# Transposing h on VectorE in 32x32 blocks instead of on TensorE

## The diff under test

VectorE transposes h, each 32x32 block by itself. So that the blocks come out in the right partitions, h is loaded with columns 0 to 127 on partitions 0 to 31, columns 128 to 255 on partitions 32 to 63, and so on; a whole group is loaded by four transfers. After the transpose partition 32q + j holds column 128q + 32k + j of piece k, and W1's rows are loaded in the same order. TensorE's transposes and their two PSUM banks are gone; ScalarE's cast and VectorE's subtraction read the transposed tile `ht_f` from SBUF. The turn of a tile is placed one tile ahead, and the order of loads in SyncE's queue is changed. Omitted here: a hunk that only merges two declarations into one line.

```diff
@@ -21,6 +21,9 @@
     n_nodes, d = x.shape
     n_edges = src.shape[0]
     kb_n = d // P
+    side = 32
+    quads = P // side
+    assert kb_n == quads
     gw = TPG * P
     last = n_nodes // gw
     last_tiles = -(-(n_nodes - last * gw) // P)
@@ -94,7 +97,11 @@
         b1_col = sb("b1_col", [P, kb_n], F32)
         b2_rows = sb("b2_rows", [P, d], F32)
         x_rows = [[sb(f"x_rows{a}{i}", [P, d], F32) for i in range(TPG)] for a in range(2)]
-        h_rows = [[sb(f"h_rows{a}{i}", [P, d], F32) for i in range(TPG)] for a in range(2)]
+        h_quads = [sb(f"h_quads{a}", [P, TPG * quads, P], F32) for a in range(2)]
+        ht_f = [sb(f"ht_f{i}", [P, d], F32) for i in range(2)]
         ht_hi = [sb(f"ht_hi{a}", [P, kb_n, gw], F32R) for a in range(2)]
         ht_lo = [sb(f"ht_lo{a}", [P, kb_n, gw], F32R) for a in range(2)]
         relu_f = [sb(f"relu_f{i}", [P, gw], F32) for i in range(2)]
@@ -135,7 +141,7 @@
         one_off, one_nbr = sb("one_off", [sorted_rows, 1], F32), nbr[0][0:sorted_rows, :]
         banks = [ctx.enter_context(nc.psum_tensor(f"bank{i}", [P, d], F32)) for i in range(8)]
-        ht_ps, l1_ps, l2_ps, count_ps = banks[0:2], banks[2:4], banks[4:6], banks[6]
+        l1_ps, l2_ps, count_ps = banks[0:2], banks[2:4], banks[4]
         w_in = sems("w_in", 2)
         consts_in = sem("consts_in")
@@ -153,8 +159,8 @@
         redone, one_ready, one_step, one_in, one_added, one_moved = (
             sem("redone"), sem("one_ready"), sem("one_step"), sem("one_in"), sem("one_added"), sem("one_moved"))
         x_in = [sems(f"x_in{a}", TPG) for a in range(2)]
-        h_in = [sems(f"h_in{a}", TPG) for a in range(2)]
-        ht_done, ht_hi_done, ht_lo_done = sem("ht_done"), sem("ht_hi_done"), sem("ht_lo_done")
+        h_in = sems("h_in", 2)
+        turned, ht_hi_done, ht_lo_done = sem("turned"), sem("ht_hi_done"), sem("ht_lo_done")
         l1_done, relu_done = sem("l1_done"), sem("relu_done")
         r_hi_done, r_lo_done = sem("r_hi_done"), sem("r_lo_done")
         l2_done, xb_done, y_done = sem("l2_done"), sem("xb_done"), sem("y_done")
@@ -244,8 +250,10 @@
             load_block(sp, 0, first_edges_in)
             for q in range(len(pieces_of(0))):
                 copy_piece(sp, 0, q, first_copied)
-            for n, w in enumerate((w1, w2)):
-                sp.dma_start(w_stage[n], w.rearrange("(k p) n -> p k n", p=P)).then_inc(w_in[n], 16)
+            for q in range(quads):
+                sp.dma_start(w_stage[0][q * side:(q + 1) * side],
+                             w1[q * P:(q + 1) * P, :].rearrange("(k j) n -> j k n", j=side)).then_inc(w_in[0], 16)
+            sp.dma_start(w_stage[1], w2.rearrange("(k p) n -> p k n", p=P)).then_inc(w_in[1], 16)
             sp.dma_start(b1_col[:], b1.rearrange("(k p) -> p k", p=P),
                          allow_slow_non_contiguous=True).then_inc(consts_in, 16)
             sp.dma_start(b2_rows[:], b2.rearrange("(o n) -> o n", o=1).to_broadcast([P, d])
@@ -257,27 +265,31 @@
                     wait(sp, y_done, count(tile) - 2 * TPG)
                     sp.dma_start(x_rows[c % 2][i][:], x[rows_of(tile), :]).then_inc(x_in[c % 2][i], 16)
-            def load_h(c, i):
-                tile = ((0, c), i)
-                if exists(tile):
+            def load_h(c):
+                group = (0, c)
+                if group_exists(group):
                     sp.wait_ge(order_known, 1)
                     s = block_of_group(c)
                     sp.wait_ge(summed, 16 * (col_at[s] + cols_of[s]))
-                    wait(sp, ht_done, count(tile) - 2 * TPG)
-                    first = (last_base if c == last else gw * (last - 1 - c)) + i * P - low_at[s]
-                    sp.dma_start(h_rows[c % 2][i][:], h_dram[s][first:first + P, :]).then_inc(h_in[c % 2][i], 16)
-
-            for load in (load_x, load_h):
-                for c in range(2):
-                    for i in range(TPG):
-                        load(c, i)
-            for c in range(-1, last):
+                    wait(sp, turned, TPG * (c - 1))
+                    first = (last_base if c == last else gw * (last - 1 - c)) - low_at[s]
+                    n = width(group)
+                    for q in range(quads):
+                        sp.dma_start(h_quads[c % 2][q * side:(q + 1) * side, 0:n // side, :],
+                                     h_dram[s][first:first + n, q * P:(q + 1) * P].rearrange("(b r) c -> r b c", r=side)
+                                     ).then_inc(h_in[c % 2], 16)
+            for c in range(2):
                 for i in range(TPG):
-                    load_h(c + 3, i)
-                    before = tile_of((0, c + 1), i - 1)
-                    if before[0][1] >= 2:
-                        load_x(before[0][1], before[1])
-            load_x(last, TPG - 1)
+                    load_x(c, i)
+            for c in range(4):
+                load_h(c)
+            for c in range(2, last + 1):
+                load_x(c, 0)
+                load_x(c, 1)
+                load_h(c + 2)
+                load_x(c, 2)
+                load_x(c, 3)
         @block.gpsimd
         def _(pool):
@@ -420,7 +432,7 @@
             for n, part in same_rows:
                 act.dma_start(dst_after[0:n - 1, part], edge_dst[1:n, part]).then_inc(after_in, 16)
             for n, hi in enumerate((w1_hi, w2_hi)):
-                act.wait_ge(w_in[n], 16)
+                act.wait_ge(w_in[n], 16 * (quads if n == 0 else 1))
                 nc.scalar.copy(hi[:], w_stage[n]).then_inc(w_hi_done, 1)
             act.wait_ge(consts_in, 32)
             act.wait_ge(eps_set, 1)
@@ -432,9 +444,9 @@
                     block_no = count((group, i))
                     tile = tile_of(plus(group, 1), i)
                     if exists(tile):
-                        act.wait_ge(ht_done, count(tile))
+                        act.wait_ge(turned, count(tile))
                         nc.scalar.copy(ht_hi[1 - half][:, :, i * P:(i + 1) * P],
-                                       ht_ps[i % 2][:].rearrange("p (k n) -> p k n", n=P)).then_inc(ht_hi_done, 1)
+                                       ht_f[i % 2][:].rearrange("p (k n) -> p k n", n=P)).then_inc(ht_hi_done, 1)
                     tile = tile_of(plus(group, -1), i - 2)
                     if exists(tile):
                         normalise(tile)
@@ -548,12 +560,15 @@
                     if exists(tile):
                         dve.wait_ge(ht_hi_done, count(tile))
                         V.tensor_tensor(ht_lo[1 - half][:, :, i * P:(i + 1) * P],
-                                        ht_ps[i % 2][:].rearrange("p (k n) -> p k n", n=P),
+                                        ht_f[i % 2][:].rearrange("p (k n) -> p k n", n=P),
                                         ht_hi[1 - half][:, :, i * P:(i + 1) * P].bitcast(F32), ALU.subtract
                                         ).then_inc(ht_lo_done, 1)
                     tile = tile_of(plus(group, -1), i - 1)
                     if exists(tile):
                         residual(tile)
+                    tile = tile_of(plus(group, 1), i + 1)
+                    if exists(tile):
+                        turn(tile)
                     tile = tile_of(group, i)
                     if exists(tile):
                         dve.wait_ge(x_in[half][i], 16 * visits(group))
@@ -567,6 +582,14 @@
                         dve.wait_ge(r_hi_done, count((group, i)))
                         V.tensor_tensor(r_lo[half][:, i, 0:n], relu_f[i % 2][:, 0:n],
                                         r_hi[half][:, i, 0:n].bitcast(F32), ALU.subtract).then_inc(r_lo_done, 1)
+            def turn(tile):
+                group, i = tile
+                dve.wait_ge(h_in[group[1] % 2], 16 * quads * visits(group))
+                wait(dve, ht_hi_done, count(tile) - 2)
+                V.transpose(ht_f[i % 2][:].rearrange("p (k b r) -> p b k r", k=kb_n, r=side),
+                            h_quads[group[1] % 2][:, i * quads:(i + 1) * quads, :]
+                            .rearrange("p b (k c) -> p b k c", c=side)).then_inc(turned, 1)
             def residual(tile):
                 group, i = tile
@@ -588,6 +611,7 @@
                 V.tensor_scalar(neg_mean[i][:], mean_var[i][:, 0:1], rstd[i][:], -1.0, ALU.mult, ALU.mult
                                 ).then_inc(neg_mean_done, 1)
+            turn(((0, 0), 0))
             over_groups(dve, group_dve)
         @block.tensor
@@ -596,17 +620,7 @@
             pe.wait_ge(faults_done, 1)
             nc.tensor.matmul(count_ps[0:1, 0:1], faults_sum[:], ones[:], start=True, stop=True
                              ).then_inc(faults_counted, 1)
-            pe.wait_ge(step_dve, 3)
             assert gw * last == sum(groups_in) * gw
-
-            def transpose(tile):
-                group, i = tile
-                rows = h_rows[group[1] % 2][i]
-                pe.wait_ge(h_in[group[1] % 2][i], 16 * visits(group))
-                wait(pe, ht_lo_done, count(tile) - 2)
```

(9 more changed lines are left out.)

## The program it belongs to

```python
def reference(x, src, dst, W1, b1, W2, b2):
    agg = segment_sum(x[src], dst, num_segments=50000)
    h = x + agg
    y = relu(h @ W1 + b1) @ W2 + b2
    return layernorm(x + y, axis=-1)
```

## Baseline

| what | value |
|---|---|
| time, median of 3 runs | 2487.51 us (2486.78 to 2488.55) |
| the profiled execution's own time | 2485.04 us |
| its span | 2483.4 us |
| PE busy | 2371.0 us (95%) |
| PEld busy (weight loads, beside PE) | 1923.5 us (77%) |
| DVE busy | 1472.1 us (59%) |
| ACT busy | 1104.6 us (44%) |
| POOL busy | 942.2 us (38%) |
| chain that ended last: PE | 95%, of which the transposes (L608) 7% |
| chain that ended last: DMA | 4% |
| DMA packets | 237820, 529.91 MB |
| h loads | 391 issues of 256 KB, median 2.9 us to landing |

### One profiled run, no edit

The page is one execution under the profiler, slowest core; times in us unless marked ns, Lnnn a source line. Parts: engine busy times, 40 slices in busy tenths (PEclk is TensorE's granted clock), DMA queues, the critical chain, the costliest instruction groups (busy, mean ns, idle before and its releaser), DMA issues.

```text
span 2483.4 us, 36576 instructions
## 1 busy us (share of the span) xinstructions
PE 2371.0 (95%) x10962; PEld 1923.5 (77%) x10962; DVE 1472.1 (59%) x3192; ACT 1104.6 (44%) x1961; POOL 942.2 (38%) x851
## 2 busy tenths in 40 slices
PE   0398999999999999999999999999999999999999
PEld 0287888888888888888888888888888888888887
DVE  2155666666666666666666666666666666666665
ACT  1143444444444444444444444444444444444444
POOL 4555554555444444444455555555554000000000
PEclk9699999999999999999999999999999999999999
DMA  9999999999989889899766666666665444444432
GB/s 286 279 344 331 345 345 332 321 337 338 327 237 234 225 227 226 225 227 232 199 162 168 168 165 163 168 168 162 165 168 159 127 135 131 127 131 133 129 110 79
DMA packets 237820, 529.91 MB, mean 213 GB/s; under 512 B 40164, under 2 KB 40660, under 8 KB 234652
## 3 DMA queue, kind: packets, MB, share of 16 engines
q0 software_dynamic: 64688, 216.43, 34.2%
q1 hardware_dynamic: 114752, 210.20, 27.3%
q10 hardware_dynamic: 58348, 102.96, 12.1%
HBM read 368.55 MB, written 263.16 MB: 254 GB/s over the span
## 4 chain that ended last, share of the span: by engine, by line
PE 95%; DMA 4%; issue 1%; POOL 0%; SPq 0%; DVE 0%; ACT 0%; POOLq 0%; DVEq 0%
PE bank L633 44%; PE bank L620 44%; PE bank L608 7%; DMA h_block<-nbr,row_in 3%; DMA h_block<-in_x_dram 1%; DMA h_rows<-h_block 0%; SPq L240 0%; POOL h_block L302 0%; POOL nbr L294 0%; POOL h_block L240 0%; ACT o_mem L459 0%; SPq L232 0%; DVE bn_parts L579 0%; DVE y_mem L576 0%; ACT std L452 0%
## 5 line engine op out<-in xcount | busy, mean ns | idle before, releaser
L302 POOL DMA_INDIRECT h_block<-nbr,row_in x327 | 509.4, 1558 | 864.0 <-DMA h_block<-nbr,row_in 801.2
L620 PE MATMUL bank<-ht_hi,w_hi 128*128 128x512 f32 x1568 | 653.1, 417 | 0.6 <-DVE ht_lo L550 0.6
L633 PE MATMUL bank<-w_hi,r_hi 128*128 128x512 f32 x1564 | 620.2, 397 | 7.4 <-issue 7.4
L620 PE MATMUL bank<-ht_lo,w_hi 128*128 128x512 f32 x1568 | 621.6, 396 | 0.0
L633 PE MATMUL bank<-w_lo,r_hi 128*128 128x512 f32 x1564 | 619.6, 396 | 0.0
L633 PE MATMUL bank<-w_hi,r_lo 128*128 128x512 f32 x1564 | 619.2, 396 | 0.0
L620 PE MATMUL bank<-ht_hi,w_lo 128*128 128x512 f32 x1568 | 618.5, 394 | 0.0
L550 DVE TENSOR_TENSOR ht_lo<-bank,ht_hi 128x512 fp32r<-128x512 f32 x391 | 270.5, 692 | 520.1 <-ACT ht_hi L436 520.1
L436 ACT CAST ht_hi<-bank 128x512 fp32r<-128x512 f32 x391 | 229.5, 587 | 698.9 <-PE bank L608 698.9
L444 ACT ACTIVATE relu_f<-bank,b_col 128x512 f32<-128x512 f32 x392 | 269.5, 688 | 606.4 <-PE bank L620 605.7
L294 POOL DMA_INDIRECT nbr<-in_x_dram,edge_src x327 | 331.4, 1013 | 102.2 <-issue 99.3
(11 more groups left out here) (42 smaller groups left out, 1227.2 us busy)
## 6 DMA issues: line engine op xcount, KB each, us to landing
x_rows<-in_x_dram SPq DMA_DIRECT2D x391, 256.0 KB, 4.0
h_rows<-h_block SPq DMA_DIRECT2D x391, 256.0 KB, 2.9
out_dram<-o_mem ACTq DMA_DIRECT2D x390, 256.0 KB, 3.8
h_block<-in_x_dram POOLq DMA_DIRECT2D x190, 512.0 KB, 7.3
nbr<-in_x_dram,edge_src POOLq DMA_INDIRECT x327, 4.5
h_block<-nbr,row_in POOLq DMA_INDIRECT x327, 5.2
h_block<-in_x_dram SPq DMA_DIRECT2D x5, 512.0 KB, 6.8
y_mem<-in_L_gnn_W_dram SPq DMA_DIRECT2D x1, 1024.0 KB, 13.3
```

What stands on the lines that cost most here:

```text
L302: pool.indirect_dma_start(h_dram[s], bass.IndirectOffsetOnAxis(ap=row_in[0:n, j:j + 1], axis=0), nbr[j % n_nbr][0:n, :], None, compute_op= ...
L620: ins = nc.tensor.matmul(l1_ps[f % 2][:, 0:n], w[:, k, f * P:(f + 1) * P], h[:, k, 0:n], start=(t == 0 and k == 0), stop=(t == 2 and k == ...
L633: ins = nc.tensor.matmul(l2_ps[i % 2][:], r[:, k, i * P:(i + 1) * P], w[:, k, :], start=(t == 0 and k == 0), stop=(t == 2 and k == kb_n - 1))
```

## Expected

The prediction took the kernel to be bound by TensorE: 2487.5 us, less 168 us for the removed transposes, plus 8 us for the start, gives 2327 us, with a range of 2310 to 2375 us.

## Timing with the edit

New time over old: 0.9437, so faster.

The changed kernel took 2348.82 us (median of 4 runs, 2330.68 to 2360.74) against 2487.15 us of the kernel before (4 runs, 2486.31 to 2488.55). The ratio is 0.9437, with a 95% interval of 0.9376 to 0.9498. The change gained 138 us, and the time now moves by 30 us from run to run, where the kernel before moved by 2 us (and by 9 us over the seven runs beside the first experiments).

The account below looks back on a forecast made before the run.

Parts of the forecast that it names:

- Four transposes cost TensorE 0.43 us a tile, 168 us in all: TensorE's steady part: removing a tile's four transposes saves 0.43 us on each of 391 tiles, 168 us less.
- VectorE has room, with 0.6 to 1.2 us for a transpose: VectorE, beside TensorE: the added block transpose makes 4.3 to 4.9 us in a tile of 5.6, so it should fit.
- The start costs 5 to 12 us, since the first turn waits for a whole group: After block 1: the first turn waits for a group of four tiles, ahead of other VectorE work; 5 to 12 us.
- The 7.4 us stall near 221 us may shrink, unless slower scatters bring it back: Load queue's wait for block 2: two x loads ahead may shrink it; a slower scatter chain would bring it back earlier.
- Sum: 2327 us, with 8 us given back: Whole kernel: 2487.5 less 168 for the transposes plus 8 for the start gives 2327 us.
- Small packets are what slows gathers and scatters: First half: small packets slow gathers, scatters and loads so TensorE waits for every group, 4.5 us on each of 50.
- the way to the other side: Slower outcome, chance 0.09: small packets stall TensorE, or VectorE needs over 2.5 us a transpose; either ends near 2550 us.

Follow-up runs that it names:

- the first experiments: Four run together: three on the changed kernel (h in 2 KB or 512-byte pieces over all partitions; last block not waited for), one 512-byte-piece kernel before; 2316.14, 2315.60, 2328.34, 2481.57 us.

## Afterwards

### Why the prediction was right, and where a step missed

The main cause of the measured gain is that TensorE lost its transposes while it was the engine that set the pace. It was busy 170 us less, and with h loaded in 2 KB pieces over all partitions, everything else of the change in place, the kernel took 2316.14 us, 170 us below the kernel before. The change itself gained 138 us, because it loads h a quarter of the columns at a time, each onto 32 partitions, and these quarter loads slow the scatters that build h: GpSimd issued the last one at 2161.6 us, where the kernel before did at 1912.8 us. TensorE, now at the last block earlier, had to wait for it. Of the 33 us between these two kernels about 20 lie in that wait, and 12 in the first 500 us, where TensorE was busy 12 us less with quarter loads.

- *Four transposes cost TensorE 0.43 us a tile, 168 us in all.* Right: a tile went from 6.03 to 5.60 us. The rows behind the prediction gave 6.03 - 5.61 = 0.42 us, or 165 us; that its 0.43 us met the measured value is the luck of rounding.
- *VectorE has room, with 0.6 to 1.2 us for a transpose.* Right: one took 711 ns. VectorE was busy 152.6 us of 200 in the stretch from 300 us, 4.3 us a tile of 5.6, and no wait of TensorE in the steady part comes from it.
- *The start costs 5 to 12 us, since the first turn waits for a whole group.* Right in size, and in part for another reason: after the wait for block 1 the first transpose ran at 129.4 us instead of 119.0 us, 10 us later. With 2 KB pieces over all partitions and groups still loaded whole it ran at 125.2 us, so about 4 of the 10 us go with the quarter loads. Nor did the other 6 us stay in the time of that run: it gained 170 us, all that the transposes were worth, and TensorE's stall at block 2 was shorter.
- *The 7.4 us stall near 221 us may shrink, unless slower scatters bring it back.* The second: TensorE waited 8.0 us between 145 and 400 us. With the 2 KB pieces over all partitions it was idle only 1.8 us between 140 and 500 us, where the kernel before was idle 7.4 us.
- *Sum: 2327 us, with 8 us given back.* This is the step that missed, by 22 us. The term for what the transfers give back was mis-sized: it held only the start. It set nothing down for a wait at the last block. With the loads of the last block released from their wait the kernel took 2328.34 us, so that wait is worth 20 us. The rest was nearly right: the quarter loads cost 12 us in the first 500 us and not 8, and without them the change gave 170 us and not 168. I had looked for the danger in the first half, where the DMA share stood at 1.01. But the scatters are one chain of 327 links: (2161.6 - 16.3) / 326 = 6.58 us a link against 5.82 us before. A delay of 0.76 us a link adds up over the whole kernel and falls due at its last block. There the kernel before had 344 us in hand (last scatter issued at 1912.8 us, first load of the last block at 2257.2 us). The slower scatters took 249 us of it, and the faster TensorE would have had this load leave near 2127 us, 130 us earlier. Together that is 379 us, 35 us more than there was. Until the last scatter had landed too, the load was 38 us late (2165.3 us); h loaded before kept TensorE at work for about 20 us of that, and it waited 17.6 us.
- *Small packets are what slows gathers and scatters* (named in the prediction as the way to the other side). As the main cause of the slower scatters this was wrong. Pieces of 512 bytes in the kernel before changed neither the last scatter (1910.4 against 1912.8 us) nor the share of the DMA engines' time that the packets of SyncE's load queue took (27.5% against 27.3%). The Trainium skill, DMA: Bandwidth & Descriptors, section Specifications, gives 512 bytes as the least transfer for line rate; that run agrees. What counts is that each transfer writes only 32 partitions: over 128 partitions the same packets brought the last scatter from 2161.6 to 2009.9 us and the time to 2315.60 us. With pieces of 2 KB the step from 128 to 32 partitions moved it from 1978.5 to 2118.7 us and the time from 2316.14 to 2323.65 us. Small pieces do have a part in the time, though: over 128 partitions they cost nothing (2315.60 against 2316.14 us), but onto 32 partitions 25 us (2348.82 against 2323.65 us), mainly because they put the last scatter from 2118.7 to 2161.6 us, past the 2127 us at which the load was due. So the few partitions alone cost 7.5 us and brought the scatters up to that moment; most of the 33 us took both.

For the partitions the Trainium skill has a mechanism: SBUF — State Buffer, section Door 1: The DMA port swizzle, says that DMA bandwidth depends on how many of 16 ports the partitions reach, that 0 to 31 reach eight, and that 0 to 63 reach no more. The run with transfers onto 64 neighbouring partitions agrees for the most part: its load queue took 36.9% of the engines' time, beside 37.8% for 32 and 29.7% for 128. It may not agree wholly: the last scatter came at 2121.3 us, 40 us before that of 32 partitions, while two traces with quarter loads differ by 19 us among themselves. The ports are therefore the likely mechanism and not a shown one. That writing 32 partitions at a time instead of all 128 is the main cause of the later scatters is shown, with either size of piece (140 and 152 us).

The spread of 30 us has its place too: the changed kernel ends by a long chain of transfers, and varies with it. With the wait for the last block taken away it was 3 us, over four times each.

Three things stay open. The last scatter is 66 us later than before even with 2 KB pieces over all partitions; whether the faster TensorE's closer traffic or the loads by whole groups do that was not tried. Quarter loads were not tried at TensorE's old pace. And the changed kernel was timed apart from these experiments and varies by 30 us, so its 20 us for the last block could be some us more or less.

### What to carry to other kernels

When a layout asks for data on a quarter of the partitions at a time, look at the partitions that each transfer writes first, and at the size of its pieces beside it: here the first delayed the scatters most, and only both together cost most of the time. When the bottleneck engine gets faster, compare the serial chains beside it, a scatter that waits for the last one above all, with the moment at which their last result is due, not only their busy share: here 0.76 us a link, over 327 links, met a deadline that had come 130 us nearer. In this kernel the time also began to vary from run to run when the path went through transfers.

### What the runs showed of the hardware

- A 32x32 block transpose on VectorE of 128x512 float32, with its strided output, took 711 ns, against 650 ns for an addition of the same size: hardly more than a plain pass.
- The same 388026 packets, of the same sizes, took the queue of the x and h loads 29.7% of the engines' time over 128 partitions, 36.9% over 64 neighbouring ones and 37.8% over 32; in the kernel before, cutting h rows from 2 KB to 512 bytes left it at 27.5% (27.3%).
- The transfers onto few partitions slow unrelated ones: the median of an x load from issue to landing was 5.2 us with the quarter loads, 4.5 us with the same pieces over all partitions, and 4.0 us with 2 KB pieces over all partitions. With 2 KB pieces onto 32 partitions it was 5.1 us.
- A wait costs a little more than itself. After 18 us without a matmul the changed kernel's TensorE began again at a granted clock of 0.50, the lower of its two levels (1.2 GHz), and had 1.00 again soon after. The 15 matmuls from 2175.76 to 2182.14 us took 6.38 us; at the usual 0.233 us each they take 3.50 us. The wait of 17.6 us and these 2.9 us together are the 20 us that the wait for the last block was worth. Timeline, then busy time by windows:

```profile
2175.76 0.79 PE L634 MATMUL bank<-ht_hi,w_hi 128*128 128x512 f32 x1 [17.60 <-DVE ht_lo L562]
...
2182.14 0.40 PE L647 MATMUL bank<-w_hi,r_hi 128*128 128x512 f32 x1
```

```profile
2175.76:2181.89 6.13, 6.13 (x14) 4.78 (x15) 5.82 (x13) 3.57 (x6) 0.00 (x0) 0.50 1.20 226
...
2190.00:2250.00 60.00, 60.00 (x258) 48.26 (x258) 45.84 (x96) 29.40 (x53) 0.00 (x0) 1.00 0.59 149
```
